# Cross-attention: the context stays transposed, and DMAs in place of turns bring its features, sums and reciprocals together

**Trace summary.** The page is one execution under the profiler, slowest core; times in us unless marked ns, Lnnn a source line. Parts: engine busy times, 40 slices in busy tenths (PEclk is TensorE's granted clock), DMA queues, the critical chain, the costliest instruction groups (busy, mean ns, idle before and its releaser), DMA issues.

```text
span 669.1 us, 16763 instructions
## 1 busy us (share of the span) xinstructions
PE 592.1 (88%) x6148; PEld 434.0 (65%) x6148; DVE 502.7 (75%) x779; ACT 424.9 (64%) x705; POOL 348.0 (52%) x295
## 2 busy tenths in 40 slices
PE   3258999999999998999999998999989999997772
PEld 3245677777767776777767776777767777765451
DVE  7146788888878887888878887888868888888722
ACT  1105767777666776777666766777657677776660
POOL 6222335555556666455555666455556655423347
PEclk9759999999999999999999999999989999999997
DMA  6943433344544432444444432345443333233111
GB/s 190 210 164 120 148 120 113 129 131 161 163 162 162 145 133 95 129 146 160 163 162 160 140 128 97 129 157 161 163 161 131 131 135 126 94 129 130 35 34 47
DMA packets 59798, 90.17 MB, mean 135 GB/s; under 512 B 4317, under 2 KB 38237, under 8 KB 59597
## 3 DMA queue, kind: packets, MB, share of 16 engines
q1 hardware_dynamic: 59724, 89.05, 41.1%
HBM read 26.68 MB, written 8.39 MB: 52 GB/s over the span
## 4 chain that ended last, share of the span: by engine, by line
PE 67%; DVE 13%; issue 8%; ACT 6%; SPq 2%; POOL 2%; DMA 1%; POOLq 0%; DVEq 0%; ACTq 0%
PE bank_b L242 15%; PE ctx_ps L341 14%; PE max_ps L355 13%; DVE row_max L504 8%; PE bank_a L242 7%; PE score_ps L367 7%; PE bank_b L321 3%; PE bank_a L308 3%; DVE qk_parts L516 2%; PE bank_c L308 2%; PE bank_a L291 2%; DVE qk_parts L519 2%; ACT neg_max L451 2%; ACT probs L469 2%; ACT qk_parts L444 2%
## 5 line engine op out<-in xcount | busy, mean ns | idle before, releaser
L504 DVE TENSOR_REDUCE row_max<-max_ps 128x4 f32<-128x1024 f32 x256 | 312.7, 1221 | 79.1 <-PE max_ps L355 75.6
L469 ACT ACTIVATE probs<-score_ps 128x1024 f32<-128x1024 f32 x256 | 262.1, 1024 | 120.5 <-PE score_ps L367 115.7
L355 PE MATMUL max_ps<-stack 63*128 63x256 f32 x1024 | 131.1, 335 | 45.4 <-DVE row_max L504 20.6
L625 POOL TENSOR_TENSOR xc_hi<-xc_raw,one_col 128x512 fp32r<-128x512 f32 x62 | 65.1, 1050 | 192.1 <-PE bank_c L242 134.0
L355 PEld LDWEIGHTS max_ps<-stack 63*128 63x128 f32 x1024 | 77.7, 188 | 103.9 <-DVE row_max L504 55.4
L341 PE MATMUL ctx_ps<-probs,v_ones 128*32 128x256 f32 x2048 | 137.6, 386 | 1.6 <-ACT probs L469 1.6
L631 POOL TENSOR_TENSOR xc_lo<-xc_raw,xc_hi 128x512 fp32r<-128x512 f32 x62 | 80.7, 1302 | 67.3 <-ACT rstd L464 64.4
L367 PE MATMUL score_ps<-stack 64*128 64x256 f32 x1024 | 103.6, 280 | 3.9 <-ACT probs L469 3.8
L649 POOL TENSOR_SCALAR normed<-z,mean_var,rstd 128x256 f32<-128x256 f32 x64 | 77.7, 1224 | 53.5 <-ACT rstd L464 53.1
L341 PEld LDWEIGHTS ctx_ps<-probs,v_ones 128*32 128x32 f32 x2048 | 53.5, 109 | 46.6 <-issue 14.0
L367 PEld LDWEIGHTS score_ps<-stack 64*128 64x128 f32 x1024 | 79.5, 187 | 5.8 <-issue 3.3
(11 more groups left out here) (65 smaller groups left out, 1021.3 us busy)
## 6 DMA issues: line engine op xcount, KB each, us to landing
stack<-qk_parts SPq DMA_DIRECT2D x96, 512.0 KB, 4.9
xc_raw<-in_x_t SPq DMA_DIRECT2D x32, 256.0 KB, 4.1
xc_raw<-in_c_t SPq DMA_DIRECT2D x32, 256.0 KB, 4.4
x_in<-in_x SPq DMA_DIRECT2D x32, 256.0 KB, 4.2
out<-normed SPq DMA_DIRECT2D x32, 256.0 KB, 4.3
stack<-probs SPq DMA_DIRECT2D x4, 512.0 KB, 10.0
stack<-neg_max SPq DMA_DIRECT2D x128, 8.0 KB
w_raw<-in_w SPq DMA_DIRECT2D x2, 512.0 KB, 5.5
```

Source lines behind the costliest of these rows:

```text
L355: mm = nc.tensor.matmul(max_ps[:, side, t, :], stack[r4][rows, pl, 0, m, t * P:(t + 1) * P], stack[r4][rows, pl, 1, m, :], start=True, sto ...
L469: nc.scalar.activation(probs[:, p0:p0 + 2].rearrange("p h t s -> p (h t s)"), score_ps[:, :, :, :].rearrange("p e t s -> p (e t s)"), ACT. ...
L504: nc.vector.tensor_reduce(row_max[m][:, :, :, pl].rearrange("p t e -> p e t"), max_ps[:, :, :, :], AX.X, ALU.max).then_inc(max_done, 1)
L625: nc.gpsimd.tensor_tensor(xc_hi[bp][:, a], xc_raw[bp][:, a], one_col[:, :].unsqueeze(2).broadcast_to([P, KT, S]), ALU.mult).then_inc(xc_hi ...
```

**Starting point.**

- median of 3 runs: 672.79 us (671.55 to 674.44)
- the profiled execution: 670.89 us, span 669.1 us
- granted TensorE clock, mean: 0.97 of full speed
- busy: TensorE matmul, VectorE, ScalarE, GpSimd: 592.1 us (88%), 502.7 us (75%), 424.9 us (64%), 348.0 us (52%)
- chain that ended last: TensorE 67%, VectorE 13%, issue 8%, ScalarE 6%
- DMA: 90.17 MB, mean 135 GB/s, 41.1% of the 16 engines' span

**Reference program.**

```python
Q = (x @ Wq.T + bq)   # split in 16 heads; K and V likewise, from the context input
scores = einsum('bhqd,bhkd->bhqk', Q, K) / sqrt(16)
attn = softmax(scores, axis=-1)
context = einsum('bhqk,bhkd->bhqd', attn, V)          # heads side by side: 256 features
y = context @ W_o.T + b_o + x
out = (y - mean(y)) / sqrt(var(y) + 1e-5) * ln_gamma + ln_beta
```

**Modification.** The three calls that turn the context and its division are gone. ScalarE still copies the context from `ctx_ps` to `ctx_t`, whose partitions hold, for each head of a group, 16 features and then 16 copies of the sum. A DMA (`move_sums`) spreads the sums over 128 partitions, VectorE takes their reciprocals (`invert_sums`), a DMA stores these to a small DRAM tensor and two DMAs spread them from there over the rows of the context (`spread_inverses`). Four DMAs (`move_context`) bring the features of `ctx_t` to rows of `context`, 128 partitions full. GpSimd multiplies the two (`scale_context`), ScalarE and VectorE split the product into its high and low part from SBUF, and the output projection takes it from there with its weights' rows reordered on the host. The output projection moves from step 1 to step 7, the projections of Q, K and V to steps 1, 3 and 5, the turns of the maxima from steps 0 and 4 to steps 1 and 5. The projections of V and the output use other PSUM banks than before; only the turns of the maxima remain in `bank_a`. Residual, statistics and the store of the result come one slot later (`n - 4`, `n - 5`), the stack of Q and K is filled for n+2 at the end of a slot (before: n+1 at its start), the loop starts at slot 8 and the last slot is B + 4.

```diff
+            def move_sums(b, r4):
+
+                sp.wait_ge(ctx_taken, GROUPS * (b + 1))
+                sp.dma_start(sums[:, :], ctx_t[r4 % 2][DK:P:2 * DK, :, :].rearrange("p g s -> p (g s)")).then_inc(sums_in, 16)
+
+            def move_context(b, r4):
+
+                wait(sp, context_lo_done, b - 1)
+                for j in range(GH):
+                    sp.dma_start(context[r4 % 2][32 * j:32 * j + 32].rearrange("p k s -> p (k s)"),
+                                 ctx_t[r4 % 2][32 * j:32 * j + DK].rearrange("p g s -> p (g s)")).then_inc(context_in[r4 % 2], 16)
+
+            def store_inverses(b, r4):
+
+                sp.wait_ge(inv_done, b + 1)
+                sp.dma_start(inv_dram[r4 % 2].rearrange("j h n -> (j h n)"), inv_sum[:, :]).then_inc(inv_stored, 16)
+
+            def spread_inverses(b, r4):
+                sp.wait_ge(inv_stored, 16 * (b + 1))
+
+
+                if isinstance(b, int) and b < 3:
+                    wait(sp, context_done, b - 1)
+                for half in range(2):
+                    sp.dma_start(inv_rows[r4 % 2][half:P:2].rearrange("p k s -> p (k s)"),
+                                 inv_dram[r4 % 2][:, half].unsqueeze(1).broadcast_to([GH, DK, KT * S])).then_inc(inv_rows_in[r4 % 2], 16)
+
             def slot(n, r4):
+                if live(n - 2):
+                    move_sums(n - 2, (r4 - 2) % RING)
                 if live(n - 1):
                     max_rows(n - 1, (r4 - 1) % RING, 1)
-                if live(n + 1):
-                    fill_stack(n + 1, (r4 + 1) % RING)
+                if live(n - 2):
+                    move_context(n - 2, (r4 - 2) % RING)
                 if live(n + 4) and not (isinstance(n, int) and n + 4 < 2):
                     load_xc(n + 4, r4 % 2)
-                if live(n - 1):
-
-                    wait(sp, z_done, n - 2)
-                    sp.dma_start(x_in[(r4 - 1) % 2][:, :, :], x[n - 1].rearrange("(t p) d -> p t d", p=P)
-                                 ).then_inc(x_in_loaded[(r4 - 1) % 2], 16)
-                if live(n - 4):
-                    sp.wait_ge(beta_done, n - 3)
-                    sp.dma_start(out[n - 4].rearrange("(t p) d -> p t d", p=P), normed[r4 % 2][:, :, :]
-                                 ).then_inc(stored[r4 % 2], 16)
+                if live(n - 2):
+
+                    wait(sp, z_done, n - 3)
+                    sp.dma_start(x_in[r4 % 2][:, :, :], x[n - 2].rearrange("(t p) d -> p t d", p=P)
+                                 ).then_inc(x_in_loaded[r4 % 2], 16)
+                if live(n - 5):
+                    sp.wait_ge(beta_done, n - 4)
+                    sp.dma_start(out[n - 5].rearrange("(t p) d -> p t d", p=P), normed[(r4 - 5) % 2][:, :, :]
+                                 ).then_inc(stored[(r4 - 5) % 2], 16)
+                if live(n - 2):
+                    store_inverses(n - 2, (r4 - 2) % RING)
                 if live(n):
                     max_rows(n, r4, 0)
+                if live(n - 2):
+                    spread_inverses(n - 2, (r4 - 2) % RING)
+                if live(n + 2):
+                    fill_stack(n + 2, (r4 + 2) % RING)
...
+            def project_out(b):
+                pe.wait_ge(context_lo_done, b + 1)
+
+                if live(b + 5):
+                    pe.wait_ge(qk_lo_done, KT * (b + 6))
                 else:
                     wait(pe, z_done, b)
-                for k2 in range(KT):
-                    for t in range(KT):
-                        mm = nc.tensor.transpose(bank_b[:, k2 * S + t * P:k2 * S + (t + 1) * P],
-                                                 context[:, t, k2 * P:(k2 + 1) * P], ident[:, :])
-                mm.then_inc(back_full, 1)
-
-            def project_out(b):
-
-                pe.wait_ge(context_lo_done, b + 1)
                 for t in range(KT):
-                    mm = three_passes(bank_b[:, t * D:(t + 1) * D],
+                    mm = three_passes(bank_c[:, t * D:(t + 1) * D],
                                       [lambda kt, t=t, u=u: u[:, kt, t * P:(t + 1) * P] for u in (context_hi, context_lo)],
                                       [lambda kt, u=u: u[:, kt, 3, :] for u in (w_hi, w_lo)])
...
                     if s == 0:
-                        if live(n - 1):
-                            turn_maxima(n - 1, (r4 - 1) % RING, 1)
                         if live(n - 2):
                             products_with_v(n - 2, (r4 - 2) % RING, GROUPS - 1)
                     elif s % 2 == 0:
-                        if s == 4 and live(n):
-                            turn_maxima(n, r4, 0)
                         if live(n - 1):
                             products_with_v(n - 1, (r4 - 1) % RING, s // 2 - 1)
-                        if s == 2 and live(n - 2):
-                            turn_context(n - 2, (r4 - 2) % RING)
-                        if s == 6 and live(n - 2):
-                            turn_back(n - 2)
                     elif s == 1:
-                        if live(n - 3):
-                            project_out(n - 3)
-                    elif s == 7:
+                        if live(n - 1):
+                            turn_maxima(n - 1, (r4 - 1) % RING, 1)
+                        if live(n + 2):
+                            project_qk(n + 2, (r4 + 2) % RING, 0)
+                    elif s == 3:
+                        if live(n + 2):
+                            project_qk(n + 2, (r4 + 2) % RING, 1)
+                    elif s == 5:
+                        if live(n):
+                            turn_maxima(n, r4, 0)
                         if live(n + 2):
                             project_v(n + 2, (r4 + 2) % RING)
-                    elif live(n + 2):
-                        project_qk(n + 2, (r4 + 2) % RING, s // 2 - 1)
+                    elif live(n - 3):
+                        project_out(n - 3)
...
+            def context_high(b, r4):
+                act.wait_ge(context_done, b + 1)
+
+                wait(act, out_full, b)
+                nc.scalar.copy(context_hi[:, :, :], context[r4 % 2][:, :, :]).then_inc(context_hi_done, 1)
...
-                    if s == 0 and live(n + 1):
-                        take_v(n + 1, (r4 + 1) % RING)
                     if s == 1 and live(n - 2):
                         take_context(n - 2, (r4 - 2) % RING, GROUPS - 1)
                     if s in (3, 5, 7) and live(n - 1):
                         take_context(n - 1, (r4 - 1) % RING, s // 2 - 1)
-                    if s in (4, 6) and live(n + 2):
-                        qk_high(n + 2, (r4 + 2) % RING, s // 2 - 2)
-                    if s == 7 and live(n - 2):
-                        context_high(n - 2)
-                    if s == 7 and live(n - 3):
-                        deviation(n - 3, (r4 - 3) % RING)
+                    if s in (2, 4) and live(n + 2):
+                        qk_high(n + 2, (r4 + 2) % RING, s // 2 - 1)
+                    if s == 5 and live(n - 4):
+                        deviation(n - 4, r4)
+                    if s == 6 and live(n + 2):
+                        take_v(n + 2, (r4 + 2) % RING)
+                    if s == 6 and live(n - 3):
+                        context_high(n - 3, (r4 - 3) % RING)
                     if live(n - 1):
                         exponentials(n - 1, s)
-                    if s == 0 and live(n - 1):
+                    if s == 1 and live(n - 1):
                         maxima_high(n - 1, 1)
-                    if s == 4 and live(n):
+                    if s == 5 and live(n):
                         maxima_high(n, 0)
 
...
-            def divide(b, t):
-                heads = turn_ps[t][:, :].rearrange("p (h c) -> p h c", c=2 * DK)
-                dve.wait_ge(turn_full, KT * b + t + 1)
-                nc.vector.reciprocal(inv_sum[:, t, :], heads[:, :, DK]).then_inc(inv_done, 1)
-                dve.wait_ge(inv_done, KT * b + t + 1)
-                nc.vector.tensor_tensor(context[:, t, :].rearrange("p (h d) -> p h d", d=DK), heads[:, :, 0:DK],
-                                        inv_sum[:, t, :].unsqueeze(2).broadcast_to([P, H, DK]),
-                                        ALU.mult).then_inc(context_done, 1)
-
-            def context_low(b):
+            def invert_sums(b):
+                dve.wait_ge(sums_in, 16 * (b + 1))
+
+                wait(dve, inv_stored, 16 * b)
+                nc.vector.reciprocal(inv_sum[:, :], sums[:, :]).then_inc(inv_done, 1)
+
+            def context_low(b, r4):
                 dve.wait_ge(context_hi_done, b + 1)
-                nc.vector.tensor_tensor(context_lo[:, :, :].rearrange("p k s -> p (k s)"), bank_b[:, :],
-                                        context_hi[:, :, :].rearrange("p k s -> p (k s)"),
+                nc.vector.tensor_tensor(context_lo[:, :, :], context[r4 % 2][:, :, :], context_hi[:, :, :],
...
-                    if s == 0 and live(n - 3):
-                        context_low(n - 3)
```

(126 more changed lines are left out.)

1 line of the change is left out of this document (removed).

**Forecast.** Floor about 621 us without the turns, but VectorE was to bind even steps: 8 us saved over slots, 1.8 by one pass fewer, some 5 lost in the tail; 661 us chosen between this and about 637, range 640 to 681.

**Outcome.** Change in run time: -5.4%.

The changed kernel takes 636.29 us (median of 4 runs, 634.42 to 637.08), against 673.22 us before on the same chip: a ratio of 0.9455, 95% interval 0.9429 to 0.9482. It is 36.9 us faster; the forecast was 661 us, with 640 as its lower end.

A forecast was written before the change was run, and what follows sets the result against it.

The forecast's parts named there:

- the turns are on TensorE's path: Twelve context turns per batch on the chain: 1.62 us a slot, 52 us over 32 batches if saved whole, which was not expected.
- the reduction becomes the limit of the even steps: Even steps without turns: 1.67 us of TensorE work, bound by VectorE through the one max_ps buffer, not much under 1.9 us.
- the turns of the maxima beside a projection: Two turns, 0.31 us, move from even steps into steps 1 and 5, lengthening these to about 2.6 us.
- step 6: Low part of the maxima and two qk_low of 0.46 us precede the reduction of this slot step: 2.45 us.
- the forecast slot: Steps 0 to 7 of a slot together: 18.2 us against 18.44, 0.25 us saved, 8 us over 32 slots.
- the case in which its step model was too strict: Slots in the middle of the kernel: up to 1.1 us a slot saved, about 637 us.
- the jump: Jump of 1.80 us per four slots, outside the slots, taken to remain; one loop pass fewer saves 1.8 us.
- The tail: End of the kernel: three DMA hops of the last batch, in place of its turns, add some 5 us.
- The feared loss: Rows of the maxima land late behind the added DMAs: 0.4 us twice a slot, about 690 us; slower overall 0.21.

**Why the prediction was wrong: the way was right, the size of two terms was not.**

**The main cause.** The change is worth 36.9 us because TensorE no longer runs twelve turns of 128 x 128 per batch. That acts twice. First, the turns' time was on the path. Of the eight steps of a slot, in which the pipeline does one batch's work, steps 2 and 6 held the turns; they went from 2.70 to 1.84 and from 2.26 to 2.16 us, 0.96 us a slot. Second, the loop of TensorE, four slots long, became short enough not to stop where it jumps back: five stops of some 2 us each, 10 us together, are gone. With the turns put back on TensorE, and everything else changed, the kernel took 688.28 us, 2.3% more than the old one; with nine of the twelve left out of the old kernel, and nothing else changed (VectorE's division too stayed), 637.63 us, 5.1% less. The whole change, at 636.29 us, gave 5.5%. The DMAs, the multiplication on GpSimd and the new order are what makes the removal possible. By themselves they gain little: with the turns put back a slot without a jump took 18.1 to 18.2 us, some 0.3 us less than the 18.43 before, and the end of the changed kernel is 8.0 us longer.

**Right: the turns are on TensorE's path, and the reduction becomes the limit of the even steps.** The forecast said that 1.62 us of turns would not be saved whole, since a step without turns cannot be much under 1.9 us while one buffer passes between TensorE and VectorE. Steps 2 and 4 measured 1.84 and, as a median, 1.87 us.

**Wrong: the turns of the maxima beside a projection.** The forecast took their 0.31 us from the place ahead of the products with V and added it to steps 1 and 5, to 2.6 us. These measured 2.40 and 2.37 us; step 1 is 0.12 us over step 3, which has the same projection without the turn. Beside an fp32r projection the turn cost about 0.1 us; ahead of the products with V it had stood on the chain with 0.31 us. Two steps, 0.4 us a slot too much.

**Wrong: step 6.** The forecast let the low part of the maxima and two more VectorE operations delay the reduction of step 6 by so much that the step took 2.45 us. In the timeline of the changed kernel (start us, us, what):

```profile
343.40 0.41 DVE L512 SCALAR_TENSOR_TENSOR neg_max<-bank_a,neg_max 8x256 fp32r<-8x256 f32 x1 [0.36 <-ACT neg_max L451]
...
343.63 0.50 PE L352 MATMUL max_ps<-stack 63*128 63x256 f32 x4
...
344.13 0.46 DVE L521 SCALAR_TENSOR_TENSOR qk_parts<-bank_c,bias_qk,qk_parts 128x256 fp32r<-128x256 f32 x1
344.52 1.20 DVE L506 TENSOR_REDUCE row_max<-max_ps 128x4 f32<-128x1024 f32 x1
...
345.78 0.50 PE L352 MATMUL max_ps<-stack 63*128 63x256 f32 x4 [0.41 <-DVE row_max L506]
```

The low part starts before the step does, and the reduction 0.89 us into it: 2.15 us, 0.3 too much in the forecast. With steps 1 and 5 that makes 0.7 of the 1.0 us by which the forecast slot, 18.2 us, was too long against 17.24. The saving per ordinary slot was 1.19 us (medians 18.43 and 17.24), not 0.25. The forecast had named 1.1 us a slot, about 637 us, as the case in which its step model was too strict; it gave that too little weight, and ended its range at 640. Its own terms gave about 668 us; the 661 was a point chosen between the two, with no row for the choice.

**Missing: the jump.** The forecast kept the 1.80 us at every jump of TensorE's loop and saved only one pass of the loop. It did not ask what the 1.80 us were, which the chain calls "issue". In the old kernel the stop, and all five in the waits of TensorE (us in total, times, longest), read:

```profile
336.01 0.50 PE L355 MATMUL max_ps<-stack 63*128 63x256 f32 x4 [1.80 <-issue]
...
PE max_ps L355 <- issue: 9.6, 5, 2.1
```

The pages have its cause beside it. The matmuls per batch are 192 before and with the turns put back, 180 after, 183 in the old kernel without nine of its turns, 204 in the changed kernel with twelve products of 32 rows and 8 columns a batch added (the counts of the pages, without four at the start, by 32); with as many weight loads, four batches in the loop make 1,536, 1,440, 1,464 and 1,632 instructions. The loops of 1,536 and more stop at the jump, with 61 to 64 packets in the instruction queue; those of 1,440 and 1,464 do not, with 23 and 18. The short products alone, which cost 0.1 us in an ordinary slot, brought the stop and the packets back: the changed kernel took 656.63 us with them, 20 us more. The packets' times say the same. The queue's line for 200 to 500 us of the span, before and after:

```profile
q8 instruction: 36, 0.59, 0.9%
...
q8 instruction: 4, 0.07, 0.1%
```

The four stand before 241 us, in the first pass of the changed kernel's loop; from there to 532 us no packet comes, while in the old kernel they come all through. The Trainium skill, "Runtime: NRT & Kernel Launch", section "Instruction fetch mechanics", says that instructions are fetched in blocks of 16 KiB, 256 instructions each, and that a taken branch whose target is not in the current window of two pages stalls until a DMA has fetched it. The trace agrees with the blocks and with the stall: 1.05 MB in 64 packets are 16.4 KB each, and the stop comes with them. It does not agree with so small a window, for a jump back over 1,464 matmuls and loads ran without a stop. The 2,048 instructions that the same section of the Trainium skill gives for TensorE are not where the stop set in here either: that lies between 1,464 and 1,536 matmuls and loads, with some 120 register and wait instructions a pass beside them in the trace.

**Off in size: the ends.** The tail was forecast 5 us longer, for three DMA hops of the last batch in place of its turns; it is 8.0 us longer. In the chain of the changed kernel the two hops through DRAM, 7.6 us together, read:

```profile
611.29 2.82 DMA inverses<-inv_sum
614.13 0.57 SPq L211
614.74 4.18 DMA inv_rows<-inverses
```

The start, which the forecast left out, is 4.2 us shorter: the first max_ps matmul starts at 31.8 and not at 36.0 us, and its wait for the first fill of the stack took 8.0 and not 14.9 us. That fill is not issued earlier (at 24.0 and 23.5 us), but its three DMAs took 2.4 us to issue and not 6.9.

**The feared loss did come, but small.** Rows of the maxima that land late behind the added DMAs were to cost 0.4 us twice a slot. In the waits of TensorE they cost 4.0 us in all:

```profile
PE max_ps L352 <- DVE row_max L506: 35.1, 79, 1.4
...
PE score_ps L364 <- DMA stack<-neg_max: 4.0, 9, 0.6
```

Step 4 shows it, 1.87 us as a median and 2.03 as a mean. With the short products added and the stack's fill moved back to its early place in the queue, the same wait was 24.3 us: the fear was sound for another order of the queue.

**What stays open.** Why a stop in the new order takes 2.2 to 3.8 us, against 1.7 to 2.1 in the old kernel. It is not the stack's fill: with that moved away the stops took 3.2 to 3.8 us, with the DMA engines busy for 0.35 of them at most. Other transfers of the new order were not tried one by one. Nor was it looked for why a second stop followed with the turns put back and none with the short products.

**What to carry to other kernels.**

Small operations on the engine that sets the pace add up: twelve 128 x 128 turns cost 1.62 us a batch, and products of a sixteenth of their width, which ran as two matmuls each, cost almost the same. Before estimating steps, read how long the same operation takes beside each neighbour it may get; and where only a model by hand stands between two forecasts, try each of its steps against a row before choosing a point between them. Look at "issue" at a loop's end and at the instruction queue's packets: if packets come with every pass, a slightly shorter loop pays beyond the work taken out of it (here 10 us).

**What the runs showed of the hardware that was not expected.**

- A loop of TensorE with 1,464 matmuls and weight loads ran without a stop at its jump, one with 1,536 stopped 1.74 to 2.11 us in the old order and 2.45 to 3.49 us in the new.
- What a stop costs depends also on the clock after it. After the nine stops of 1.46 to 1.98 us, all in the old order, the granted clock stayed at 1.00; after the eleven of 2.45 to 3.83 us, all in the new order, it fell to 0.50, the 1.2 GHz level. Of two between, it stayed after the one of 2.17 us in the new order and fell after the one of 2.11 us in the old kernel, where the next slot took 19.81 us in place of 18.43. After the stop of 3.73 us, in which TensorE did nothing, it was 0.62 and 0.53 over the next two stretches of 2 us, and the sixteen products with V took 1.93 us instead of 1.07. So four jumps with the turns put back cost 31 us (12 in the stops at the jump, 6 in a second stop after each, and some 13 where the clock was low), and five in the old kernel some 10 us. Two stretches of the old kernel, the first with its stop of 1.80 us (us, busy us of each engine with counts, granted clock, DMA share, GB/s):

```profile
334.00:336.00 2.00, 0.21 (x2) 0.00 (x1) 0.23 (x1) 0.59 (x1) 1.94 (x3) 1.00 0.00 0
336.00:338.00 2.00, 1.99 (x27) 1.05 (x28) 1.23 (x1) 1.21 (x2) 1.92 (x2) 1.00 0.04 8
```

- A float32 product of 32 rows and 8 columns ran as two matmuls and held TensorE for 0.09 us (0.28 us for three), against 0.11 us for each further 128 x 128 turn.
